# Two 4x4 grids of convolutions: borders zeroed on two engines, a rewritten middle, and another order of moves

### What is the reference?

```python
x = x + L0(gn(x))      # 4x4 grid of 3x3 convolutions, 48 -> 48 channels, relu
x = x + L1(gn(x))      # one 3x3 convolution, 16 -> 16, last row and column masked
x = x + L2(gn(x))      # gates: relu(sign(<u, sum v>)) * u, and the same for v
x = x + L3(gn(x))      # a second 4x4 grid
# a grid cell (col, row): ins = right of (col-1,row), up of (col-1,row+1), down of (col,row-1)
y = relu(conv3x3(concat(ins), W[col, row]) + b[col, row])
right, up, down = split(y, 3, axis=1)
```

### Which lines change?

1. The borders of `inp` and `shifts` are zeroed by ScalarE copies (from `zeros`) with a semaphore of their own, in the entry, around its first weight conversion and root. GpSimd keeps those of `normed16` and `cell_out`.
2. The middle's order is new on all three engines. The b = 0 statistics of step 1 come before the last cell of b = 1 on TensorE; keep-busy matmuls on zeros stand before most statistics. ScalarE takes the root from the bank (VectorE's scaling of the variance goes), and writes the high plane of the normalised input from `res` with a bias `centre` = -mean*scale; VectorE only writes the low plane.
3. SyncE moves down before up (for three-output cells up came first).

```diff
-CELL_BUSY = {
-    (3, 3, 1): 10,
-}
+CELL_BUSY = {(32, 1): 10}
...
-            for s in streams_out(c, r):
+            for s in sorted(streams_out(c, r), key=[DOWN, UP, RIGHT].index):
...
         def _(pool):
+            pool.memset(eps4[:, :], 0.25 * GN_EPS)
...
-            for b in range(HALVES):
-                for r in range(ROWS):
-                    pool.memset(inp[b][r][:, :, 0, 0:STORED:PAIRS, :], 0.0)
-                    last = pool.memset(inp[b][r][:, :, 1, 0:STORED:PAIRS, :], 0.0)
-                    if (b, r) in shifts:
-                        last = pool.memset(shifts[b, r][:, :, 0:STORED:PAIRS, :], 0.0)
-            last.then_inc(zeroed, 1)
...
-            for st in cells[1:2 * N_GRID]:
+            for st in cells[1:2 * N_GRID - 1]:
                 grid_cell(st)
...
+            busy_before(("mean", 1, 0), 10)
             group_mean(1, 0)
+            busy_before(("var", 1, 0), 3)
             group_var(1, 0)
+            grid_cell(cells[2 * N_GRID - 1])
+            conv_in_place(conv0, 12)
             group_mean(1, 1)
-            conv_in_place(convs[0], 5)
+            conv_in_place(conv0, 15)
             group_var(1, 1)
-            conv_in_place(convs[0])
-            conv_in_place(convs[1], 8)
+            conv_in_place(conv0)
+            conv_in_place(conv1, 9)
             group_mean(2, 0)
-            conv_in_place(convs[1], 13)
+            conv_in_place(conv1, 12)
             group_var(2, 0)
-            conv_in_place(convs[1], 24)
+            conv_in_place(conv1, 21)
             partner_sums(("gates", 2, 0))
-            conv_in_place(convs[1])
+            conv_in_place(conv1)
+            busy_before(("mean", 3, 0), 18)
             group_mean(3, 0)
+            busy_before(("var", 3, 0), 4)
             group_var(3, 0)
+            busy_before(("mean", 2, 1), 4)
             group_mean(2, 1)
-            conv_in_place(root_cell, 1)
+            busy_before(("var", 2, 1), 4)
             group_var(2, 1)
-            conv_in_place(root_cell, 8)
+            conv_in_place(root0, 12)
             partner_sums(("gates", 2, 1))
-            conv_in_place(root_cell, 18)
+            conv_in_place(root0)
+            busy_before(("mean", 3, 1), 6)
             group_mean(3, 1)
-            conv_in_place(root_cell, 23)
+            busy_before(("var", 3, 1), 4)
             group_var(3, 1)
-            conv_in_place(root_cell)
+            busy_before(root1, 8)
...
+            def zero_pads(b, r):
+                pad = zeros[:, 0:2 * PITCH].rearrange("p (e x) -> p e x", e=2).unsqueeze(1).broadcast_to([128, NI, 2, PITCH])
+                for plane in range(2):
+                    last = act.copy(inp[b][r][:, :, plane, 0:STORED:PAIRS, :], pad)
+                if (b, r) in shifts:
+                    last = act.copy(shifts[b, r][:, :, 0:STORED:PAIRS, :], pad[0:3 * Q])
+                return last
...
             def square_root(n, b):
-                act.wait_ge(var_ready[b], n + 1)
-                act.activation(root[:, b:b + 1], var4[:, b:b + 1], ACT.Sqrt).then_inc(root_ready[b], 1)
+                j = jobs["var", n, b][0]
+                act.wait_ge(sums_ready, j + 1)
+                act.activation(root[:, b:b + 1], bank[j % BANKS][:, 0:1], ACT.Sqrt, bias=eps4[:, 0:1],
+                               scale=0.25).then_inc(root_ready[b], 1)
+
+            def high_part(n, b):
+                act.wait_ge(centre_ready[b], 1 if n == 1 else 2)
+                act.activation(normed16[b][:, 0, 0:PAIRS, 1:1 + SIDE], res[:, b, :].rearrange("p (a x) -> p a x", a=PAIRS),
+                               ACT.Identity, bias=centre[:, b:b + 1], scale=scale[:, b:b + 1]).then_inc(high_split, 1)
...
+            for r in range(2):
+                zero_pads(0, r)
             weights_high(0)
             square_root(0, 0)
+            for r in range(2, ROWS):
+                zero_pads(0, r)
+            for r in range(ROWS):
+                last = zero_pads(1, r)
+            last.then_inc(pads_zeroed, 1)
             square_root(0, 1)
...
-            for st in cells[:2 * N_GRID]:
-                evacuate(st)
+            for st in cells[:2 * N_GRID - 1]:
+                grid_cell(st)
             square_root(1, 0)
+            high_part(1, 0)
+            grid_cell(cells[2 * N_GRID - 1])
             square_root(1, 1)
+            high_part(1, 1)
             square_root(2, 0)
             square_root(3, 0)
+            high_part(3, 0)
             square_root(2, 1)
+            evacuate(cells[2 * N_GRID])
             square_root(3, 1)
+            high_part(3, 1)
...
 (VectorE's list)
             stats(1, 0)
             group_mean(1, 0)
+            pack(cells[2 * N_GRID - 2], 0, [0])
             group_var(1, 0)
+            pack(cells[2 * N_GRID - 2], 0, [1])
+            group_scale(1, 0)
+            group_centre(0)
+            step(normalise(0))
+            low_part(1, 0)
             grid_cell(cells[2 * N_GRID - 1])
-            group_root(1, 0)
             stats(1, 1)
-            group_scale(1, 0)
             group_mean(1, 1)
-            enter(1, 0)
             group_var(1, 1)
-            group_root(1, 1)
             group_scale(1, 1)
-            enter(1, 1)
+            group_centre(1)
+            step(normalise(1))
             conv_add(("conv", N_GRID, 0))
             stats(2, 0)
             group_mean(2, 0)
+            low_part(1, 1)
...
```

More of the change, by code:

```diff
@@ L222, in program_order @@
     entry = [("mean", 0, 0), ("var", 0, 0), ("mean", 0, 1), ("var", 0, 1)]
[L223 to L227, removed]
+    middle = [("mean", 1, 0), ("var", 1, 0), ("cell", N_GRID - 1, 1), ("mean", 1, 1), ("var", 1, 1), ("conv", N_GRID, 0),
+              ("mean", 2, 0), ("var", 2, 0), ("gates", 2, 0), ("conv", N_GRID, 1), ("mean", 3, 0), ("var", 3, 0),
+              ("mean", 2, 1), ("var", 2, 1), ("gates", 2, 1), ("cell", N_GRID + 1, 0), ("mean", 3, 1), ("var", 3, 1)]
+    return entry + grid(0)[:-1] + middle + grid(N_GRID + 1)[1:]
 def jobs_of(st):
@@ L263, in build @@
         own = sb("own", [128, HALVES, 2], F32)
-        mean, offset, share, var4, root, inverse, better, scale = (
+        mean, offset, share, ratio, root, inverse, better, scale = (
             sb(name, [128, HALVES], F32) for name in
-            ("mean", "offset", "share", "var4", "root", "inverse", "better", "scale"))
+            ("mean", "offset", "share", "ratio", "root", "inverse", "better", "scale"))
+        centre = sb("centre", [128, HALVES], F32)
+        eps4 = sb("eps4", [128, 1], F32)
         rowsum = sb("rowsum", [128, HALVES, SIDE], F32)
@@ L281, in build @@
         zeroed = sem("zeroed")
+        pads_zeroed = sem("pads_zeroed")
         zeros_ready = sem("zeros_ready")
@@ L289, in build @@
         stat_ready = [sem(f"stat_ready{b}") for b in range(HALVES)]
-        var_ready = [sem(f"var_ready{b}") for b in range(HALVES)]
+        centre_ready = [sem(f"centre_ready{b}") for b in range(HALVES)]
         root_ready = [sem(f"root_ready{b}") for b in range(HALVES)]
@@ L505, in _ @@
             last.then_inc(zeroed, 1)
-            for b in range(HALVES):
-                for r in range(ROWS):
-                    pool.memset(inp[b][r][:, :, 0, 0:STORED:PAIRS, :], 0.0)
-                    last = pool.memset(inp[b][r][:, :, 1, 0:STORED:PAIRS, :], 0.0)
-                    if (b, r) in shifts:
-                        last = pool.memset(shifts[b, r][:, :, 0:STORED:PAIRS, :], 0.0)
-            last.then_inc(zeroed, 1)
-            for b in range(HALVES):
-                for k in range(2):
+            for k in range(2):
+                for b in range(HALVES):
                     pool.memset(cell_rows[b][k][:, :, 0:PITCH:PITCH - 1], 0.0)
@@ L635, in partner_sums, with busy_before @@
                 pe.matmul(bank[j % BANKS][:, 0:SIDE], partner, tokens[:, b, :], start=True, stop=True).then_inc(sums_ready, 1)
+            def busy_before(st, n):
+                j = jobs[st][0]
+                pe.wait_ge(*emptied[j - BANKS])
+                keep_busy(j, n)
             def grid_cell(st):
@@ L645, in grid_cell @@
                     if k == 0:
-                        keep_busy(j, CELL_BUSY.get((SETS[i][1], SETS[i][2], b), 0))
-                        pe.wait_ge(zeroed, 2)
+                        keep_busy(j, CELL_BUSY.get((i, b), 0))
+                        pe.wait_ge(pads_zeroed, 1)
                         pe.wait_ge(weights_ready, split_no[i])
@@ L668, in _ @@
             conv_in_place(cells[0])
-            for st in cells[1:2 * N_GRID]:
+            for st in cells[1:2 * N_GRID - 1]:
                 grid_cell(st)
-            convs = [("conv", N_GRID, b) for b in range(HALVES)]
-            root_cell = ("cell", N_GRID + 1, 0)
+            conv0, conv1 = [("conv", N_GRID, b) for b in range(HALVES)]
+            root0, root1 = cells[2 * N_GRID:2 * N_GRID + 2]
+            busy_before(("mean", 1, 0), 10)
             group_mean(1, 0)
+            busy_before(("var", 1, 0), 3)
```

(101 more changed lines are left out.)

### What did one profiled run look like?

The page is one execution under the profiler, slowest core; times in us unless marked ns, Lnnn a source line. Parts: engine busy times, 40 slices in busy tenths (PEclk is TensorE's granted clock), DMA queues, the critical chain, the costliest instruction groups (busy, mean ns, idle before and its releaser), DMA issues.

```text
span 455.5 us, 12344 instructions
## 1 busy us (share of the span) xinstructions
PE 404.4 (89%) x5098; PEld 202.0 (44%) x5098; DVE 305.7 (67%) x563; ACT 189.7 (42%) x283; POOL 211.9 (47%) x403
## 2 busy tenths in 40 slices
PE   5899999969999797986684799997998999997974
PEld 3344444434454353543332355544454554444442
DVE  5598988426685345968758689975626773448675
ACT  2156532534444245556000335532434534347463
POOL 9065777945564535110000067754965584333300
PEclk9799999979999899899795999998999999998999
DMA  6055679957888538340000046577665887443601
GB/s 219 1 155 151 145 187 224 178 124 178 154 196 121 117 73 185 78 85 1 1 0 1 1 110 167 144 182 173 161 146 111 161 181 139 80 98 59 106 2 46
DMA packets 27302, 52.87 MB, mean 116 GB/s; under 512 B 11632, under 2 KB 13296, under 8 KB 27248
## 3 DMA queue, kind: packets, MB, share of 16 engines
q1 hardware_dynamic: 14416, 30.24, 28.5%
q0 software_dynamic: 12544, 21.14, 22.5%
q10 hardware_dynamic: 288, 0.72, 0.4%
HBM read 12.81 MB, written 0.52 MB: 29 GB/s over the span
## 4 chain that ended last, share of the span: by engine, by line
PE 45%; DVE 19%; DMA 13%; SPq 8%; POOL 5%; issue 5%; ACT 4%; DVEq 0%; ACTq 0%
PE bank L559 32%; PE bank L603 12%; DMA inp<-cell_out 12%; SPq L492 8%; DVE cell_out L953 5%; POOL inp L539 4%; DVE inp L922 2%; DVE cell_out L947 2%; ACT act_out L760 2%; POOL shifts L529 2%; DVE inp L709 2%; DVE normed L853 1%; ACT cell_out L754 1%; DVE w_heavy L808 1%; DMA raw<-weights_in 1%
## 5 line engine op out<-in xcount | busy, mean ns | idle before, releaser
L539 POOL DMA_DIRECT2D inp<-cell_out x320 | 170.8, 542 | 161.3 <-DVE cell_out L953 158.4
L559 PE MATMUL bank<-inp,w_heavy 128*32 128x512 f16 (+1 forms) x1536 | 144.9, 392 | 10.6 <-DMA inp<-cell_out 10.4
L760 ACT ACTIVATE act_out<-bank,bias 128x512 f32<-128x512 f32 x160 | 104.8, 686 | 93.0 <-PE bank L603 48.9
L953 DVE TENSOR_TENSOR cell_out<-act_out,cell_out 128x512 f16<-128x512 f32 x156 | 107.4, 695 | 48.1 <-ACT act_out L760 44.1
L559 PE MATMUL bank<-inp,w_light 96*32 96x512 f16 (+2 forms) x1440 | 117.8, 389 | 14.5 <-DVE inp L922 12.0
L559 PEld LDWEIGHTS bank<-inp,w_heavy 128*32 128x32 f16 (+1 forms) x1536 | 66.6, 104 | 80.0 <-issue 25.3
L559 PEld LDWEIGHTS bank<-inp,w_light 96*32 96x32 f16 (+2 forms) x1440 | 60.0, 103 | 71.2 <-issue 16.8
L754 ACT ACTIVATE cell_out<-bank,bias 128x512 f16<-128x512 f32 x56 | 38.8, 693 | 99.1 <-PE bank L559 87.9
L603 PE MATMUL bank<-cell_out,w_first 32*128 32x512 f16 x1296 | 72.1, 378 | 0.0
L529 POOL DMA_DIRECT2D shifts<-inp x48 | 29.3, 616 | 54.4 <-DMA inp<-cell_out 54.4
L947 DVE CAST cell_out<-act_out 128x512 f16<-128x512 f32 x100 | 42.7, 427 | 14.5 <-ACT act_out L760 13.8
(11 more groups left out here) (51 smaller groups left out, 176.0 us busy)
## 6 DMA issues: line engine op xcount, KB each, us to landing
inp<-cell_out SPq DMA_DIRECT2D x96, 72.2 KB, 3.5
inp<-cell_out SPq DMA_DIRECT2D x96, 71.2 KB, 3.8
raw<-weights_in SPq DMA_DIRECT2D x8, 672.0 KB, 5.1
inp<-cell_out POOLq DMA_DIRECT2D x128, 36.1 KB, 3.0
raw<-weights_in SPq DMA_DIRECT2D x8, 576.0 KB, 5.0
inp<-cell_out POOLq DMA_DIRECT2D x128, 35.1 KB, 3.1
shifts<-inp POOLq DMA_DIRECT2D x16, 144.5 KB, 3.3
inp<-cell_out POOLq DMA_DIRECT2D x32, 72.2 KB, 4.0
```

Source lines behind the costliest of these rows:

```text
L539: pool.dma_start(to, source).then_inc(signal, 16)
L559: last = pe.matmul(bank[j % BANKS][p:p + m, :], home[i][0:rows, w:w + m], source[:, off:off + PAIRS, dx:dx + SIDE], start=n == 0, stop=n = ...
L760: act.activation(act_out[:, n % T_RING, :], bank[j % BANKS][:, :], ACT.Relu, bias=bias[:, col + part[k]:col + part[k] + 1], scale=1.0 / W_ ...
L953: dve.tensor_tensor(low, t, high, ALU.subtract).then_inc(cell_written, 1)
```

### How long did it take before?

| | |
|---|---|
| time, median of 2 | 452.85 us (452.69 to 453.01) |
| profiled execution | 457.51 us, span 455.5 us |
| TensorE busy | 404.4 us, 89% |
| VectorE busy | 305.7 us, 67% |
| GpSimd busy | 211.9 us, 47% |
| ScalarE busy | 189.7 us, 42% |
| mean granted TensorE clock | 0.951 |
| 200 to 260 us (end of the first grid, middle): TensorE busy by tens of us | 8.32, 6.25, 7.69, 7.76, 4.74, 6.91 |

### What did the forecast say?

The prediction took TensorE, which rarely rests there, to bound the middle of both grids, with gains where it rests or runs slowly. 452.85 - 6.5 (entry) - 8 (middle) - 9 (down's moves) gave about 429.5; predicted 430 us, range 423 to 438.

### What happened to the run time?

New time over old: 0.954, so faster.

The kernel after takes 434.46 us (median of 11 runs, 430.28 to 437.33) against 455.27 us of the kernel before, timed beside it (median of 10 runs, 451.36 to 461.05). The ratio is 0.954, 95% interval 0.9492 to 0.9587: 4.6% faster.

A forecast was written before the change was run, and what follows sets the result against it.

The forecast's parts named there:

- down's moves ahead of up's: Both grids: down leaves 2.4 us sooner; about 8 us of waits and some of 6 us lost clock go, -9 us.
- The entry: Before the first convolution: normalise no longer slowed by GpSimd, some 4.1 us; first 56 matmuls some 3.4 us, not 5.96; -6.5 us.
- The middle: Between the grids: convolution starts some 2 us sooner, runs in about 6 us, statistics get shorter; -8 from about 41 us.
- a saving that didn't exist: In the middle: each remaining statistic loses one VectorE operation and one hop, about 0.3 us.
- its 1.55 us wait for the partner sums: In the middle: VectorE's 1.55 us wait for the partner sums shrinks; no separate size given.
- The way to the other side: Middle and moves: VectorE and ScalarE wait mutually, delayed up causes equally long waits, ending at 456 us; chance of slower 0.01.

### Why was the prediction right, and where it was not?

The prediction was 430 us (423 to 438) from 452.85 us; it came to 434.46 us, with 455.27 us of the kernel before beside it. The share saved is 4.6%, forecast 5.0%. The three parts were the right ones, but that the sum held is partly luck: the order of the moves gave more than its term, the middle less than half of its own, and the entry probably less.

**The main cause: down's moves ahead of up's (forecast 9 us, measured 10 to 14 us).** The cell below a cell is the next to run, and it waits for down. With up's four transfers issued first on the Sync queue, at about 0.6 us each, down left 2.4 us later. With that one line changed the old kernel went from 455.24 to 444.62 us (ratio 0.978, 7 to 13 us by its interval), and with it undone the new kernel went from a ratio of 0.954 to 0.9851 (some 14 us). In four profiled kernels with up first TensorE waits 9.4 to 15.4 us for moved inputs, in four with down first 0 to 4.0 us. The means (11.3 and 2.5 us) differ by 8.8 us, while the two grids together differ by 13.3 us. The rest fits the clock: in the kernel before, after the wait of 3.57 us, the granted clock was 0.50 from 95 to 99 us, and the 40 matmuls from 94.97 to 102.22 us took 7.25 us; with down first in the old kernel the same wait was 0.76 us and the same 40 matmuls took 4.40 us. This is the forecast mechanism, waits and lost clock. Its size was put too low for the new kernel; for the old one 9 us lies inside the interval.

Two things were simpler in the forecast than in the traces. The 2.4 us that down leaves sooner are only a part: ahead of the wait of 3.57 us the transfer itself took 6.03 us, with down first 3.52 us. And up's delay costs TensorE no wait of its own, but VectorE's waits before packing up went from 10.2 to 13.8 us in the old kernel; one of 3.39 us stands in the chain ahead of the 0.76 us that TensorE still waited. Beside the 25 us that VectorE waits less for down (41.7 to 16.5 us) this is little.

**The entry (forecast 6.5 us, measured about 4.4 us).** With only the borders moved from GpSimd to ScalarE the kernel took 450.85 us against 455.24 (ratio 0.99, 2.5 to 6.6 us by its interval, which just reaches the forecast). One half was right: the first normalise took 4.61 us while GpSimd cleared borders beside it and 0.55 us once it was done earlier, though ScalarE wrote borders at that time; the convolution started 3.6 us sooner. The SBUF page of the Trainium skill (SBUF — State Buffer, "Who interferes with whom") has it that VectorE in its two-port modes and GpSimd exclude each other, with `tensor_scalar` among the operations that can enter these modes, and that ScalarE never waits on anyone; the trace agrees, 4.61 us beside GpSimd and 0.55 us beside ScalarE. The other half, that after a shorter rest the first 56 matmuls would take 3.4 us and not 5.96, holds in some executions only. Three kernels with the same entry have 3.27, 3.81 and, in the profile of the changed kernel, 5.83 us; with the borders alone moved it was 3.77 us. The Trainium skill (TensorE: Matmul & The Clock Gate, Part 1) says that the number of slow matmuls at the start of one kernel varies from run to run; the three profiles of one entry agree.

**The middle (forecast 8 us, measured 3.4 us): the step that failed.** The forecast was that keep-busy matmuls and the b = 0 statistics taken ahead of the last cell would start the convolution 2 us sooner, run it in 6 us, and save another 3.5 us behind it. With the new middle alone the kernel took 452.01 us against 455.24 (ratio 0.9902, 2.4 to 6.6 us by its interval). In the profile of the changed kernel, counted from the last b = 0 cell, the convolution started after 11.8 us, before after 12.0; from there to VectorE's reading of it took 6.92 us, before 8.41; and from there to the b = 1 cell of the second grid 26.78, before 28.50. So 0.2, 1.5 and 1.7 us.

The first cause is the clock. Ten keep-busy matmuls end at 204.02 us, TensorE rests 2.79 us until the statistic comes, the granted clock falls to 0.50 from 207 to 212.5 us, and the first grid's last cell, which now stands between the statistics and the convolution, takes 4.03 us where it took 2.17. The clock falls once more (0.63 and 0.68 from 233 to 238 us), and there VectorE waits 1.47 us for the partner sums, where the forecast had its 1.55 us shrink. With the rests filled (34 and 6 keep-busy matmuls for 10 and 3, and more ahead of later statistics) the kernel took 430.92 us, the clock stayed at 1.00 all through the middle, that cell took 2.17 us, the convolution started after 10.3 us, VectorE waited 0.18 us for the partner sums, and the middle took 42.45 us and not 45.50, 6.5 us less than before the change. The statistics came at the same distance from the last b = 0 cell (6.15 and 6.16 us) in both, so it is the pace that changed.

The second cause is a saving that didn't exist. Each remaining statistic was to lose one VectorE operation and one hop, 0.3 us. The scaling of the variance only moved behind the root (0.16 us ahead of it, now 0.22 us behind). In the entry, from the start of the variance matmul to the normalise, it is 1.63 us, before 1.55; in the middle, from the last statistic to the second grid's b = 1 cell, 4.38 us, before 4.54. Five such statistics at 0.3 us are, as an estimate, the 1.5 us that are missing beside the clock's 3.05; no run takes them apart.

**The way to the other side** (VectorE and ScalarE waiting for each other, up's delay becoming the new wait, 456 us) didn't come. By their single runs the parts add up: down's moves 2.2%, the borders 1.0%, the new middle 1.0%, together 4.2% against 4.6% for all, each of the three known to 0.5 or 0.6%.

### What carries over to other kernels?

Where several transfers leave on one queue as soon as a tile is written, put the one that the next piece of work needs first: here each issue ahead of it cost 0.6 us. A rest ahead of dense matmuls can cost twice, once as a wait and again at the lower clock, so price a removed wait with what follows it. Keep-busy matmuls pay only if they reach up to the work they protect and not beyond: the same kind of fill gave 3 us in the middle and only pushed the convolution back in the entry. Before a saving on a chain of small operations is counted, list the chain before and after: an operation that moves to the other side of a wait saves nothing.

### What was not expected?

- One VectorE operation of 0.55 us was held for 4.61 us, over a chain of eight GpSimd memsets of 0.5 to 0.84 us each, not over one of them, and ended 0.3 us after the last. With the borders on GpSimd and the new middle it was 3.99 us, again ending 0.3 us after the last. Statistics (0.69 us each) ran beside GpSimd's border memsets without any delay.
- In the entry, keep-busy matmuls of 256 columns took 0.13 us each in the profile of the changed kernel (8 in 1.07 us) but 0.22 us each when there were 20 of them (4.43 us), where the granted clock was 1.00; in the middle 34 of them took 3.89 us, 0.11 each. Why isn't settled.
- With one entry and one set of instructions, the first 56 matmuls took 3.27 to 5.83 us, and the rest ahead of them doesn't sort them: 3.27 us came behind a rest of 1.32 us, 5.83 behind 1.28, 3.81 behind 0.67.
